# Attention and feed-forward layer on eight cores: four-column max transposes, reordered feed-forward and tail, one K copy moved to VectorE

**Profile.** How to read it: one execution, slowest core, us unless ns; L and a number is a source line. 1 busy time by engine, 2 the same in 40 slices (tenths; PEclk the granted TensorE clock), 3 DMA queues, 4 the chain that set the end, 5 groups by cost and what they waited for, 6 DMA issues and landing times.

```text
span 97.3 us, 1938 instructions; the slowest of 8 cores (95.8 to 97.3 us)
## 1 busy us (share of the span) xinstructions
PE 81.7 (84%) x690; PEld 53.8 (55%) x690; DVE 74.0 (76%) x139; ACT 62.6 (64%) x116; POOL 64.7 (66%) x105
## 2 busy tenths in 40 slices
PE   4967978999877969999999799998797899999300
PEld 1324636664435643367355654763596799999200
DVE  5494669999999894678898999646649588577570
ACT  0605678734996799459957969789416875466820
POOL 6999202995599579999966999967206653456600
PEclk9999999999999999999999999999999999999995
DMA  0768998913534999950000000000000000000033
GB/s 6 198 127 225 323 217 163 317 70 108 197 118 105 170 253 184 300 144 1 0 7 0 0 0 0 7 0 0 0 0 0 7 0 0 0 0 0 0 108 108
DMA packets 8724, 8.42 MB, mean 87 GB/s; under 512 B 2812, under 2 KB 7692, under 8 KB 8716
## 3 DMA queue, kind: packets, MB, share of 16 engines
q1 hardware_dynamic: 7884, 7.92, 31.5%
q10 hardware_dynamic: 832, 0.40, 1.8%
HBM read 6.30 MB, written 1.57 MB: 81 GB/s over the span
## 4 chain that ended last, share of the span: by engine, by line
PE 51%; DVE 23%; DMA 7%; ACT 6%; issue 4%; POOL 3%; SPq 2%; DVEq 0%; ACTq 0%; POOLq 0%
PE ps L1190 9%; DVE nmax L720 8%; PE ps L999 8%; PE ps L990 7%; DMA xT<-in_attn_xT 7%; PE ps L961 4%; PE ps L1127 3%; PE ps L1201 3%; PE ps L972 3%; PE ps L962 2%; DVE power L643 2%; PE ps L905 2%; DVE power L649 2%; PE ps L927 2%; PE ps L1007 2%
## 5 line engine op out<-in xcount | busy, mean ns | idle before, releaser
L720 DVE TENSOR_REDUCE nmax<-ps 128x2 f32<-128x1024 f32 (+3 forms) x24 | 24.3, 1040 | 3.8 <-PE ps L962 3.5
L515 ACT ACTIVATE probs<-ps 128x512 f32<-128x512 f32 x40 | 22.1, 591 | 7.1 <-PE ps L990 6.8
L419 POOL TENSOR_TENSOR f_l<-f_full,f_h 128x256 fp32r<-128x256 f32 x12 | 9.0, 754 | 11.1 <-ACT f_h L576 11.1
L990 PE MATMUL ps<-q_st,k_st 98*128 98x256 bf16 (+3 forms) x72 | 13.5, 284 | 2.2 <-ACT probs L515 1.3
L338 POOL TENSOR_SCALAR_AFFINE_SELECT probs<-probs 128x512 f32<-128x512 f32 x16 | 10.5, 675 | 1.9 <-ACT probs L515 1.7
L961 PE MATMUL ps<-k_st,q_st 98*128 98x384 bf16 (+2 forms) x48 | 10.2, 275 | 0.9 <-DVE nmax L720 0.6
L962 PE MATMUL ps<-k_st,q_st 124*128 124x128 bf16 x64 | 10.4, 220 | 0.2 <-DVE nmax L720 0.2
L372 POOL TENSOR_TENSOR lifted<-w_raw,power 128x384 f32<-128x384 f32 x6 | 5.9, 998 | 6.1 <-DVE power L649 6.1
L571 ACT ACTIVATE sgate<-ps,s_gate 128x256 f32<-128x256 f32 x12 | 5.7, 473 | 6.4 <-PE ps L1190 6.4
L990 PEld LDWEIGHTS ps<-q_st,k_st 98*128 98x128 bf16 x72 | 5.7, 97 | 6.7 <-ACT q_st L511 2.4
L838 DVE SCALAR_TENSOR_TENSOR f_full<-ps,s_up,sgate 128x256 f32<-128x256 f32 x12 | 5.7, 479 | 4.5 <-ACT sgate L571 4.4
(11 more groups left out here) (126 smaller groups left out, 204.5 us busy)
## 6 DMA issues: line engine op xcount, KB each, us to landing
w_raw<-in_ffn_gate_w SPq DMA_DIRECT2D x2, 384.0 KB, 5.9
w_raw<-in_ffn_up_w SPq DMA_DIRECT2D x2, 384.0 KB, 5.1
q_st<-q_scratch SPq DMA_DIRECT2D x4, 192.0 KB, 5.9
k_st<-k_scratch SPq DMA_DIRECT2D x4, 192.0 KB, 6.5
w_raw<-in_ffn_down_w SPq DMA_DIRECT2D x2, 384.0 KB, 9.7
xT<-in_attn_xT SPq DMA_DIRECT2D x2, 256.0 KB, 6.3
resid<-in_attn_x SPq DMA_DIRECT2D x1, 512.0 KB, 8.0
w_qk<-in_attn_Wq ACTq DMA_DIRECT2D x2, 128.0 KB, 5.5
```

Source lines behind the costliest of these rows:

```text
L419: pool.tensor_tensor(f_l[:, ic, cols], f_full[:, n % 3], f_h[:, ic, cols].bitcast(F32), ALU.subtract).then_inc(flo_ready, 1)
L515: act.activation(probs[:, w % 2, u, :], ps[:, u % 2, :], ACT.Exp, scale=SCALE).then_inc(exp_done, 1)
L720: dve.tensor_reduce(nmax[:, w % 2, i, heads[0]:heads[-1] + 1], src, AX.X, ALU.max, negate=True).then_inc(max_taken, 1)
L990: m = pe.matmul(ps[:, u % 2, c0:c0 + n], k_st[0:RP, w, h, P * j:P * j + P], q_st[0:RP, w, h, q0:q0 + n], start=True, stop=True)
```

**Timings so far.**

| | before |
|---|---|
| time, median of 3 runs | 99.18 us (99.1 to 99.52) |
| the profiled execution's own time | 99.07 us |
| span of its slowest core | 97.3 us (cores 95.8 to 97.3) |
| busy PE, DVE, ACT, POOL | 84%, 76%, 64%, 66% of the span |
| chain that ended last | PE 51%, DVE 23%, DMA 7%, ACT 6%, issue 4%, POOL 3% |

**Task.**

```python
q, k, v = (einsum('tc,hcd->htd', x, W) + b for W, b in ((Wq, bq), (Wk, bk), (Wv, bv)))
probs = softmax(q @ k.T * D ** -0.5 + causal)
x = layernorm(x + concat_heads(probs @ v) @ Wo + bo)
quantized = lambda w: w.astype(float8_e4m3fn).astype(x.dtype)
fuse = silu(x @ quantized(gate_w) * gate_scale) * (x @ quantized(up_w) * up_scale)
x = layernorm(x + fuse @ quantized(down_w) * down_scale)
```

**Change tried.**

- The maxima of two heads are laid out as four columns (two parts of two heads), so `max_rows` makes four transposes of four columns instead of eight of two. The stacks get four rows for maxima instead of two, behind the 96 rows of parts instead of ahead of them; `empty_rows` copies four rows, each read twice, and the ones of the key stack (a pattern that picks the head's own rows) are built once by VectorE.
- The copy of group 1's first two key heads goes from ScalarE (one of the `stack` calls) to VectorE, behind `rest(3)`; `take_power(2)` and `make_magic(2)` go from ahead of `take_max(1, 0)` to behind `take_max(1, 3)`.
- `attend_first(0)` goes ahead of `scores(1, 0)`.
- The masks' loads for groups 2 and 3 copy filled stacks; the load of group 3's stack waits until group 2's has landed.
- Feed-forward: of the second half's two norms one goes from ScalarE to VectorE; `largest(1)` goes ahead of `first_sum(0)`, `largest(NQ - 1)` behind the sixth `fuse`; `transpose_h(0)` goes ahead of `project_o(0, 3)`.
- End: the first half's output sums are spread over the second half's fuses; the last low part is made by VectorE instead of GpSimd; the last `down` products, the sums, the square roots and the norms go block by block.

```diff
-    RM, RP = 2, 2 + NP * D
+    RS, RM = NP * D, 4
+    RP = RS + RM
...
-            return ps[0:RM, MB if n else YB, :].bitcast(BF16)
+            return ps[RS:RP, MB if n else YB, :].bitcast(BF16)[:, 0:T]
...
-            sp.wait_ge(zeros_ready, 1)
-            sp.dma_start(q_st[0:RM, 2:G].rearrange("p g h t -> p (g h) t"),
-                         zero_rows[:, :].unsqueeze(1).to_broadcast([RM, 2 * HG, T])).then_inc(zeros_loaded, 16)
-            sp.wait_ge(pool_const, 7 + 2 * MG)
-            for stack, rows in ((q_st, mask_q), (k_st, mask_k)):
-                sp.dma_start(stack[RP:RA, 2:G].rearrange("p g h (b t) -> p (g h b) t", b=TB),
-                             rows[RP:RA, :].unsqueeze(1).to_broadcast([RA - RP, 2 * HG * TB, P])).then_inc(mask_loaded, 16)
+            for n, stack in enumerate((q_st, k_st)):
+                sp.wait_ge(mask_filled, 1 + 2 * n)
+                sp.dma_start(stack[RS:RA, 2:G], stack[RS:RA, 0:2]).then_inc(mask_loaded, 16)
...
+            sp.wait_ge(stack_loaded[2], STACKED)
             load_stack(3)
...
-                pool.tensor_copy(mpart[:, :, 0, heads], nmax[:, w % 2, :, heads]).then_inc(mhi_ready, 1)
+                pool.tensor_copy(mpart[:, :, v, 0], nmax[:, w % 2, :, heads]).then_inc(mhi_ready, 1)
                 pool.wait_ge(mhi_ready, n + 1)
-                pool.tensor_tensor(mpart[:, :, 1, heads], nmax[:, w % 2, :, heads], mpart[:, :, 0, heads], ALU.subtract).then_inc(mpart_ready, 1)
+                pool.tensor_tensor(mpart[:, :, v, 1], nmax[:, w % 2, :, heads], mpart[:, :, v, 0], ALU.subtract).then_inc(mpart_ready, 1)
...
-            for ic in range(IC):
+            for ic in range(IC - 1):
                 f_lo(1, ic)
-                if ic == IC - 1:
-                    take_rstd(0, veps2_ready, veps2, rstd2, rstd2_ready)
+            take_rstd(0, veps2_ready, veps2, rstd2, rstd2_ready)
...
-                act.activation(q_st[0:RM, w, 2 * v:2 * v + 2, :].rearrange("a h t -> a (h t)"), max_row_bank(2 * w + v), ACT.Copy).then_inc(rows_out, 1)
+                if w + v == 0:
+                    act.wait_ge(mask_loaded, 32)
+                act.activation(q_st[RS:RP, w, 2 * v:2 * v + 2, :], max_row_bank(2 * w + v).unsqueeze(1).to_broadcast([RM, 2, T]), ACT.Copy).then_inc(rows_out, 1)
...
-            stack(5)
             for w in range(LG):
                 for u in range(NU):
                     exps(w, u)
                     if u == 1:
                         if w == 0:
-                            stack(6)
+                            stack(5)
...
-                if n == 2 * IC - 1:
-                    f_hi(1, IC - 2)
+                if n in (1, 2 * IC - 1):
+                    f_hi(*divmod(n - 1, IC))
                 silu(*divmod(n, IC))
...
-                if 0 < n < 2 * IC - 1:
+                if 1 < n < 2 * IC - 1:
                     f_hi(*divmod(n - 1, IC))
                 if n == 3:
                     act.wait_ge(shift_ready, 1)
                     act.wait_ge(rstd_ready, 2)
-                    for tb in range(TH, TB):
-                        act.activation(resid[:, tb, :], resid[:, tb, :], ACT.Identity, scale=rstd[:, tb:tb + 1],
-                                       bias=shift[:, 1, tb - TH:tb - TH + 1]).then_inc(second_ready, 1)
+                    act.activation(resid[:, TH, :], resid[:, TH, :], ACT.Identity, scale=rstd[:, TH:TH + 1],
+                                   bias=shift[:, 1, 0:1]).then_inc(second_ready, 1)
...
-            act.wait_ge(mom2_ready, TB)
-            act.activation(std2[:], moments2[:, TH:TB, 1], ACT.Sqrt, bias=eps[:, 0:1]).then_inc(std2_ready, 1)
+            for tb in range(TH, TB):
+                act.wait_ge(mom2_ready, tb + 1)
+                act.activation(std2[:, tb - TH:tb - TH + 1], moments2[:, tb, 1:2], ACT.Sqrt, bias=eps[:, 0:1]).then_inc(std2_ready, 1)
...
+            def fill_tail_k(h):
+
+                out = k_st[RS:RA, 0:2].rearrange("p g (e h) (b t) -> p (g e) h b t", h=2, b=TB)[:, :, h]
+                dve.tensor_copy(out, tail_k[RS:RA, h].unsqueeze(1).unsqueeze(1).to_broadcast(list(out.shape))).then_inc(mask_filled, 1)
...
+            for h in range(2):
+                dve.tensor_scalar(tail_k[RS:RA, h, :], mask_k[RS:RA, :], below[RS:RA, 0:1], head_rows[RS:RA, h:h + 1],
+                                  ALU.mult, ALU.add).then_inc(tail_ready, 1)
+            dve.wait_ge(tail_ready, 2)
+            for h in range(2):
+                fill_tail_k(h)
...
-            dve.tensor_scalar(k_st[0:RP, 0, 0:2, :], ps[0:RP, K01_BANK:K01_BANK + 2, :], k_one[0:RP, 0:1], None,
-                              ALU.add).then_inc(dve_stacked, 1)
+            dve.tensor_copy(k_st[0:RS, 0, 0:2, :], ps[0:RS, K01_BANK:K01_BANK + 2, :]).then_inc(dve_stacked, 1)
...
             rest(3)
+            dve.wait_ge(select_full, 6)
+            dve.tensor_copy(k_st[0:RS, 1, 0:2, :], ps[0:RS, MX:MX + 2, :]).then_inc(dve_stacked, 1)
             take_power(1)
             make_magic(1)
-            take_power(2)
-            make_magic(2)
             take_max(1, 0)
             for w in range(LG):
                 for u in range(1, NM):
                     take_max(w + 1, u)
+                    if w == 0 and u == 3:
+                        take_power(2)
+                        make_magic(2)
...
+            largest(1)
...
+            def scale_out(tb):
+                dve.wait_ge(down_full, tb + 1)
+                dve.tensor_tensor(y_sum[:, tb, :], ps[:, DB[tb], 0:C], s_down[:], ALU.mult).then_inc(down_out, 1)
+
+            def sum_out(tb):
+                dve.wait_ge(down_out, tb + 1)
+                dve.tensor_tensor(y_sum[:, tb, :], y_sum[:, tb, :], resid[:, tb, :], ALU.add).then_inc(ysum_ready, 1)
+
+            def out_stats(tb):
+                dve.wait_ge(ysum_ready, tb + 1)
+                dve.bn_stats(stats2[:, tb, :], y_sum[:, tb, :]).then_inc(st2_ready, 1)
+
+            def out_moments(tb):
+                dve.wait_ge(st2_ready, tb + 1)
+                dve.bn_aggr(moments2[:, tb, :], stats2[:, tb, :]).then_inc(mom2_ready, 1)
+
+            def norm_out(tb):
+                dve.wait_ge(std2_ready, tb - TH + 1)
+                dve.reciprocal(rstd2[:, tb:tb + 1], std2[:, tb - TH:tb - TH + 1]).then_inc(inverse2_ready, 1)
+                dve.wait_ge(inverse2_ready, tb - TH + 1)
+                dve.tensor_scalar(y_out[:, tb, :], y_sum[:, tb, :], moments2[:, tb, 0:1], rstd2[:, tb:tb + 1],
+                                  ALU.subtract, ALU.mult).then_inc(y_ready, 1)
 
             for ic in range(IC):
                 fuse(0, ic)
                 if ic == 0:
                     first_sum(1)
+                    first_stats(TH)
+                if ic == 1:
+                    first_stats(TH + 1)
                     first_moments(1)
                 if ic == 3:
-                    largest(NQ - 1)
+                    dve.wait_ge(rstd_ready, 2)
+                    r = resid[:, TB - 1, :]
+                    dve.tensor_scalar(r, r, moments[:, TB - 1, 0:1], rstd[:, TB - 1:TB], ALU.subtract, ALU.mult).then_inc(second_ready, 1)
                 if ic == 4:
                     h_lo(1)
-            largest(1)
+            largest(NQ - 1)
             for ic in range(IC):
                 fuse(1, ic)
                 if ic == 0:
                     flag_overflow()
+                if ic == 1:
+                    scale_out(0)
+                    sum_out(0)
                 if ic == 2:
-                    sum_out(range(1))
+                    out_stats(0)
+                    scale_out(1)
+                    sum_out(1)
+                if ic == 3:
+                    out_stats(1)
                 if ic == 4:
-                    sum_out(range(1, 2))
-            out_moments(0)
-            dve.wait_ge(mom2_ready, TH)
-            dve.tensor_scalar(veps2[:, 0:TH], moments2[:, 0:TH, 1], EPS, None, ALU.add).then_inc(veps2_ready, 1)
-            sum_out(range(TH, TB))
-            out_moments(1)
-            norm_out()
+                    out_moments(0)
+                    out_moments(1)
+                    dve.wait_ge(mom2_ready, TH)
+                    dve.tensor_scalar(veps2[:, 0:TH], moments2[:, 0:TH, 1], EPS, None, ALU.add).then_inc(veps2_ready, 1)
+            dve.wait_ge(fhi_ready, 2 * IC)
+            dve.tensor_tensor(f_l[:, IC - 1, HALF[1]], f_full[:, (2 * IC - 1) % 3], f_h[:, IC - 1, HALF[1]].bitcast(F32),
+                              ALU.subtract).then_inc(flo_last, 1)
+            scale_out(TH)
+            sum_out(TH)
+            scale_out(TH + 1)
+            out_stats(TH)
+            sum_out(TH + 1)
+            out_moments(TH)
+            out_stats(TH + 1)
+            out_moments(TH + 1)
+            norm_out(TH)
+            norm_out(TH + 1)
...
-                for h in range(2):
-                    for i in range(TB):
-                        m = pe.transpose(max_row_bank(2 * w + v)[:, T * h + P * i:T * h + P * i + P], mpart[:, i, :, 2 * v + h], ident_bf[:])
```

(98 more changed lines are left out.)

8 lines of the change are left out of this document (1 added, 7 removed).

**Estimate beforehand.** No single engine was taken as the bound: VectorE from 16.4 to 31 us, then mostly TensorE to about 70 us. Terms 1.4 + 0.4 + 0.4 + 0.4 = 2.6 us off 99.18 gave 96.6 us; predicted 96.7 us, 95.4 to 98.6.

**Effect.** New time over old: 0.9757, so faster.

The changed kernel takes 96.86 us (median of 3 runs, 96.78 to 96.92) against 99.18 us; the ratio is 0.9757 (95% interval 0.9719 to 0.9794), 2.3 us less. The span of its slowest core is 95.2 us.

The account below looks back on a forecast made before the run.

Parts of the forecast that it names:

- Halving the transposes: Attention stage, TensorE: half as many transposes, each set of eight 0.61 us on the chain, should give 1.4 us.
- The moved K copy and the two weight steps: VectorE, group 1's maxima: first maximum some 1.4 us sooner, up to 1.3 us lost again; counted as nothing, within a microsecond.
- the early values product: Attention stage, TensorE: moves work without removing any; counted as zero.
- The split of the two norms: Feed-forward stage: one of two ScalarE norms, 0.99 us together on the chain, goes to VectorE; about 0.4 us gained.
- The end: Last fuse no longer behind sums and statistics, some 0.4 us; last low part on VectorE instead of GpSimd, 0.4 us.
- the tail: Block-by-block work at the end of the kernel; counted as even.
- The way to the other side: VectorE limits until group 1's maxima are through; added copy and early mask-row set-up delay everything: about 99.8 us; slower 0.07.

**Why the prediction was right in its time and wrong in several of its parts.**

The forecast was 96.7 us and the kernel takes 96.86 us. That the sum came so near is in good part luck, as its errors go both ways: the attention stage, counted at 1.4 us, gave 0.10 us, and most of what it lacked came from a move that was not counted (0.43 us) and from the feed-forward stretch, which gave 0.85 us instead of 0.4 us.

**The main cause.** The gain comes from the order of the work behind the attention stage. With the orders of the feed-forward stage and the end put back, and all else kept, the kernel was at 0.9985 of the time before (95% interval 0.9923 to 1.0047). Of the 2.17 us between the first maximum and the end, only the 0.10 us of the attention stage remained.

**"Halving the transposes gives 1.4 us, nearly all on the path": wrong, and the largest term.** It was read from the chain of waits, where seven or eight transposes stood with 0.48 to 0.61 us in each of five places. With the halved set made twice again, the attention stage, from the first maximum to the first transpose of the feed-forward stage, grew by 0.24 us, from 52.19 to 52.43 us. The stage also goes at the pace of ScalarE, with its exponentials and its copies of the maximum rows: when those copies read and wrote other partitions, the stage moved by 0.65 us. A piece of a chain is what was last on one execution; it is not what the end moves by when the piece shrinks. (The 0.24 us hold with the copies where the change put them; the halving was not tried with copies at partition 0. An estimate for that case: the stage takes 52.72 us before and 51.54 us with the copies at partition 0, and 0.43 us of the difference belong to a move told below. That leaves some 0.75 us for all the changes of the attention stage together, half of the 1.4 us.)

**What the attention stage lost at the same time was not foreseen.** The four rows lie at partitions 96 to 99 instead of 0 and 1. In the timeline the copy then no longer overlaps with the exponentials on either side: 1.67 us from the exponential before it to the one behind it, against 1.38 us before. With the rows put at partition 0 (of another tile, so that the scores lack their maxima), the stage was 0.65 us shorter, 51.54 instead of 52.19 us at the median of the cores; three cores gained less, one of them nothing, as TensorE there waited up to 0.8 us for the load of group 3's keys. Where this bites shows in the start of the transposes, counted from the first maximum (us, median over the cores):

| row set | before | changed | rows at partition 0 |
|---|---|---|---|
| group 1, first and second | 17.70, 20.92 | 17.45, 20.50 | 17.42, 20.48 |
| group 2, first and second | 27.76, 30.89 | 27.12, 30.46 | 27.10, 30.12 |
| group 3, first and second | 37.04, 39.77 | 36.76, 39.80 | 36.26, 38.99 |

The change is 0.64 us ahead at group 2's first set, and at group 3's second set nothing of it is left; with the rows at partition 0 it is 0.78 us ahead there. The Trainium skill, "ScalarE: Activation LUTs", section "What ACT_TABLE_LOAD costs", says that back-to-back activations overlap by about 93 ns. The trace agrees at partition 0, where an activation of 1.00 us lets the next start after 0.90 us; for the copy at partition 96 the measurement differs, the next starts 1.04 us after it. In "VectorE: DVE Perf Modes", section "Two Vector instructions with no wait between them", the Trainium skill lets an instruction of VectorE start only when the earlier ones have ended if its input or output starts in another quadrant (group of 32 partitions) than the last one in the same memory. ScalarE's copies behave here as the Trainium skill has it for VectorE; no run here tries VectorE itself.

**"The moved K copy and the two weight steps count nothing, within a microsecond": not shown alone, and probably too low.** The copy took 1.21 us against 1.28 us foreseen. The first maximum of group 1 came 1.02 us sooner, counted from the first maximum (13.30 to 12.28 us), against 1.4 us. Group 1's second row set came 0.42 us sooner, so less was lost again than feared; the weight steps took 1.04 us together at the new place against 2.75 us at the old. An estimate of what it gave: the stage gained 0.10 us in all, 0.24 us came from the halving, and the place of the rows cost 0.65 us; if these add up, some 0.5 us is left for this part, the early values product and the mask loads together.

**"The split of the two norms gives 0.4 us": nearly right; the stretch gained twice that.** With both norms back on ScalarE the stretch from the first gate product to the second half's transposes grew by 0.29 us. A step that the prediction passed over gives as much: half of the second half's statistics and all of its moments wait until the second fuse is through. With them ahead of that fuse again, the stretch grew by 0.31 us. Before, TensorE waited 0.66 us for that fuse:

```profile
75.13 0.39 PE L1190 MATMUL ps<-hT_h,w_gate 128*128 128x256 f32 x1 [0.66 <-DVE f_full L838]
```

and in the changed kernel the same product follows the one ahead of it:

```profile
75.06 0.39 PE L1207 MATMUL ps<-hT_h,w_gate 128*128 128x256 f32 x1
```

The order of the statistics is not all of that wait: with them ahead of the fuse again it came back as 0.17 us, not as 0.66 us. Most of the rest is one small step of VectorE ahead of the fuse, on the 128x2 moments. Before, it started while GpSimd made the first low part, and ended with it:

```profile
73.94 0.73 POOL L419 TENSOR_TENSOR f_l<-f_full,f_h 128x256 fp32r<-128x256 f32 x1 [4.58 <-ACT f_h L576]
74.01 0.68 DVE L812 TENSOR_SCALAR veps<-moments 128x2 f32<-128x2 f32 x1
```

In the changed kernel the first high part is ahead of a `silu`, and the low part is through before that step starts:

```profile
72.64 0.74 POOL L415 TENSOR_TENSOR f_l<-f_full,f_h 128x256 fp32r<-128x256 f32 x1 [3.14 <-ACT f_h L565]
74.45 0.17 DVE L807 TENSOR_SCALAR veps<-moments 128x2 f32<-128x2 f32 x1
```

With all orders behind the attention stage put back the step took 0.67 to 0.69 us again, and with the statistics alone put back it stayed at 0.17 us. So by the traces the move of that high part takes 0.5 us off VectorE ahead of the fuse; what it gives the stretch was not run alone. The norm and the statistics make 0.60 of the 0.85 us, if they add up. The rest is open between that high part and a weight maximum that left its place between two fuses.

**The order of `project_o(0, 3)` and the transposes: passed over, worth 0.43 us.** The attention stage is longer by that much with the orders behind it put back, and the product stood in the chain of before with just that, ahead of the transposes:

```profile
68.80 0.43 PE ps L1127 x2
```

It now runs while ScalarE and VectorE make the parts that the first gate product waits for. TensorE's wait ahead of that product, before and in the changed kernel:

```profile
70.47 0.36 PE L1190 MATMUL ps<-hT_h,w_gate 128*128 128x256 f32 x1 [0.59 <-DVE hT_l L823]
```

```profile
70.21 0.36 PE L1207 MATMUL ps<-hT_h,w_gate 128*128 128x256 f32 x1 [0.15 <-DVE hT_l L818]
```

This move was not run alone.

**"The end gives 0.8 us and the tail is even": the sum right, the parts not.** Up to the last down product 0.50 us went instead of 0.8 us, and behind it, where nothing was counted, 0.32 us. The last low part took 0.43 us instead of 0.74 us, near the 0.4 us foreseen, and TensorE no longer waits for it as it did before:

```profile
90.67 0.36 PE L1201 MATMUL ps<-w_down,f_h 128*128 128x256 f32 x1 [0.36 <-POOL f_l L419]
```

Behind the last product the first block's square root now runs under the second block's sums; before, VectorE waited 0.42 us for both. How the 0.50 us divide between the last fuse, the low part and the order of the `down` products was not tried.

**The way to the other side**, that VectorE stays the limit through group 1's maxima and delays all behind, did not happen: group 1's row sets start 0.25 and 0.42 us sooner.

**What to carry to other kernels.**

Before a term of a sum is taken from the chain of waits, look in the timeline at what the next engine does meanwhile: if another engine sets nearly the same pace, the shorter piece turns into a wait. Moves of order that fill a wait with work that was needed anyway (a product behind transposes, statistics behind a fuse) show when the timelines of the engines are laid side by side, and here they were worth more than the work removed. When a layout moves rows to another partition, look at the distance of the starts around each instruction that touches them, since its duration alone hardly changes (1.00 to 1.02 us).

**What the runs showed of the hardware.**

An instruction of ScalarE of four rows that begins at partition 96, between instructions that begin at partition 0, gives up the overlap on both sides: 0.15 us ahead of it and 0.14 us behind it. Four rows at partition 0 overlap like two rows there (0.47 and 0.91 us against 0.48 and 0.90 us), and flat or repeated reading makes no difference (both 0.63 and 1.04 us). Whether the place of the rows read or of those written counts, and what other start partitions do, was not tried.

A step of VectorE on 128x2 numbers that started while GpSimd ran a 128x256 subtraction ended with it and took 0.67 to 0.69 us on all eight cores of the kernel before. The same step took 0.17 us in the changed kernel, where that subtraction had ended. No run was made for this alone.
